# The first head-mixing sublayer as one block, with queries projected inside its loop

## What was changed

The three blocks before the loop, the issue of the loads and the loop itself become one block, so only waits between single engines are left. x is loaded first, in four parts, and the context once (before it was loaded twice). Queries are projected inside the loop, three tiles ahead, straight into the PSUM tile that the products read; their bias is a third matmul in place of VectorE's addition, and ScalarE copies them to `QX` where it copied from `QX` before. The transposes of the context are spread over eight rounds of the loop. GpSimd adds the output bias to x tile by tile, where VectorE did it in one operation. VectorE takes the rows' statistics of the new x inside the loop, so the next layer norm doesn't.

```diff
-def setup(k):
...
-            sp.dma_start(CX[:], ctx_v).then_inc(ctx_loaded, 16)
-            sp.dma_start(k.X[:], x_v).then_inc(loaded, 16)
...
-            for n in range(NG * NC):
...
-                    ins = pe.transpose(pt[:, n % 4, q * P:(q + 1) * P],
-                                       CX[:, g * GT + q, c * P:(c + 1) * P], k.ident[:])
...
-def row_statistics(v, rows, stats, work, stats_done, step, var_ready, root_ready):
+def row_statistics(v, rows, stats, work, stats_done, step, var_ready, root_ready, meanwhile=None):
...
+    if meanwhile is not None:
+        meanwhile()
     v.wait_ge(root_ready, 1)
...
-            layer_norm(k, "h")
...
-                v.tensor_tensor(k.X[:], k.X[:], bias[:].unsqueeze(1).broadcast_to([P, NT, D]), ALU.add).then_inc(summed, 1)
-                for t in range(NT):
-                    v.wait_ge(projected, t + 1)
-                    v.tensor_tensor(QX[:, t, :, :], pq[:, t % 4, 0:H * W17].rearrange("p (h w) -> p h w", w=W17),
-                                    M[:, 1, :].unsqueeze(1).broadcast_to([P, H, W17]), ALU.add).then_inc(kept, 1)
...
+            for g in range(NG):
+                sp.dma_start(k.X[:, g * GT:(g + 1) * GT, :], x_v[:, g * GT:(g + 1) * GT, :]).then_inc(x_in[g], 16)
+            sp.dma_start(WqT[:], by_column("Wq")).then_inc(qk_in, 16)
...
+            sp.dma_start(CT[:], ctx_v).then_inc(ctx_in, 16)
+            sp.dma_start(WvT[0:DK, :], by_column("Wv")).then_inc(v_in, 16)
...
+            sp.dma_start(Wo[:], inp["L0_xattn_Wo"].rearrange("(j p) d -> p j d", p=P)).then_inc(out_in, 16)
...
+            pool.wait_ge(ctx_in, 16)
+            pool_by_dim(pool, 0, 2)
+            for t in range(NT):
+                pool_products1(pool, t)
+                pool_by_dim(pool, 2 + 3 * t, 5 + 3 * t)
+                if t == 2:
...
+                    for u in range(3):
+                        pool_bias(pool, u)
+                elif t >= 3:
+                    pool_bias(pool, t)
+            pool_constants(pool)
...
+        @block.vector
+        def _(v):
+            for g in range(NG):
+                v.wait_ge(x_in[g], 16)
+                for t in range(g * GT, (g + 1) * GT):
+                    v.bn_stats(out=k.stats[:, t, :], in_=k.X[:, t, :]).then_inc(stats_done, 1)
+            v.wait_ge(stats_done, NT)
+            row_statistics(v, None, k.stats, work, stats_done, ln_step, var_ready, root_ready, lambda: dve_spread(v))
+            dve_rows(v, 0, GT)
+            dve_block_diagonal(v)
+            dve_rows(v, GT, 2 * GT)
+            dve_products1(v, 0)
+            dve_rows(v, 2 * GT, 3 * GT)
+            dve_spread_values(v)
+            dve_rows(v, 3 * GT, NT)
+            for t in range(NT):
+                dve_centre(v, t)
+                if t + 1 < NT:
+                    dve_products1(v, t + 1)
+                dve_mix(v, t)
                 if t == 0:
+                    dve_bias(v)
+                else:
+                    dve_add(v, t - 1)
                 if t >= 2:
+                    v.wait_ge(added, t - 1)
+                    k.tile_stats(v, t - 2)
...
+        def pe_query(pe, t):
+            pe.wait_ge(xn_copied, NC * (t // GT + 1))
+            if t >= 2:
+                pe.wait_ge(prod1_ready, t - 1)
+                pe.wait_ge(query_kept, t - 1)
+            out = up[:, t % 2, 0:H * W17]
+            for c in range(NC):
+                pe.matmul(out, k.XNT[:, c, t * P:(t + 1) * P], BD[:, c, :, :].rearrange("p h w -> p (h w)"),
+                          start=c == 0, stop=False)
+            pe.matmul(out, k.ident[:], M[:, 1, :].unsqueeze(1).broadcast_to([P, H, W17]),
+                      start=False, stop=True).then_inc(projected, 1)
...
+        def pe_context(pe, n):
...
+            for q in range(GT):
+                ins = pe.transpose(ctx_bank[:, q * P:(q + 1) * P], CT[:, g * GT + q, c * P:(c + 1) * P], k.ident[:])
+            ins.then_inc(ctx_turned, 1)
...
+            pe_rows(pe, 0)
+            pe.wait_ge(BD_ready, NC)
+            pe_query(pe, 0)
+            pe_query(pe, 1)
+            for g in range(1, NG):
+                pe_rows(pe, g)
+            pe_values(pe)
+            pe_scores(pe, 0)
+            pe_query(pe, 2)
+            pe_back(pe, 0)
+            for t in range(NT):
                 if t >= 1:
+                    pe_mix(pe, t - 1)
+                if t + 1 < NT:
+                    pe_scores(pe, t + 1)
+                if t + 3 < NT:
+                    pe_query(pe, t + 3)
                 if t >= 1:
+                    pe_project(pe, t - 1)
+                if t + 1 < NT:
+                    pe_back(pe, t + 1)
+                if 2 <= t < 2 + NG * NC:
+                    pe_context(pe, t - 2)
...
+        def act_query(act, t):
+            act.wait_ge(projected, t + 1)
+            act.copy(QX[:, t, :, :].rearrange("p h w -> p (h w)"), up[:, t % 2, 0:H * W17]).then_inc(query_kept, 1)
```

More of the change, by code:

```diff
@@ L344, in head_mix_attention @@
     NJ = H // 2
+    VH = 8
+    x_v = inp["x"].rearrange("b (t p) d -> p (b t) d", p=P)
+    ctx_v = inp["ctx_1024"].rearrange("b (t p) d -> p (b t) d", p=P)
+    col = lambda name: inp["L0_xattn_" + name].rearrange("(v a) -> v a", a=1)
+    by_column = lambda name: inp["L0_xattn_" + name].rearrange("i v -> v i")
+    k.expert_id = k.sbuf("expert_id", [P, 2, 8], FP32)
+    k.top_rows = k.sbuf("router_rows", [P, 3, NT], FP32)
+    k.before = k.sbuf("router_before", [P, P], BF16)
+    k.ones = k.sbuf("router_ones", [P, P], BF16)
+    ids = k.sbuf("expert_id_int", [P, 2, 8], I32)
+    x_in = [k.sem(f"h_x_in{g}") for g in range(NG)]
+    qk_in, v_in, out_in, ctx_in = (k.sem("h_" + s) for s in ("qk_in", "v_in", "out_in", "ctx_in"))
+    (cleared, ident_ready, own_step, ids_made, by_dim, biased, spread, folded, M_kept, BD_ready, summed, stats_done,
+     ln_step, var_ready, root_ready, xn_ready, xn_turned, xn_copied, projected, query_kept, ctx_turned, ctx_copied,
+     prod1_ready, prod1_rest, sumT, sumT_kept, back, centred, exp_done, prod2_ready, mixT, mixT_kept, projected2,
+     added, step) = (k.sem("h_" + s) for s in (
+         "cleared", "ident_ready", "own_step", "ids_made", "by_dim", "biased", "spread", "folded", "M_kept", "BD_ready",
+         "summed", "stats_done", "ln_step", "var_ready", "root_ready", "xn_ready", "xn_turned", "xn_copied",
+         "projected", "query_kept", "ctx_turned", "ctx_copied", "prod1_ready", "prod1_rest", "sumT", "sumT_kept",
+         "back", "centred", "exp_done", "prod2_ready", "mixT", "mixT_kept", "projected2", "added", "step"))
     with ExitStack() as es:
@@ L348, in head_mix_attention @@
         CI = k.sbuf("h_CI", [P, NT, HD, H], FP32, es)
+        XN = k.sbuf("h_xn", [P, NT, D], FP32, es)
+        work = k.sbuf("h_ln_work", [P, 6, NT], FP32, es)
+        mean, var, root, rstd = (work[:, j, :] for j in range(4))
         WF = k.sbuf("h_WF", [P, NC, D], FP32, es)
         bias = k.sbuf("h_bias", [P, D], FP32, es)
[L351 to L374, removed]
[L375 to L445 removed]
@@ new lines, in head_mix_attention @@
+        WqT = k.sbuf("h_WqT", [DK, HD], FP32, es)
+        WqR = k.sbuf("h_WqR", [DK, 8, HD], FP32, es)
+        WkT = k.sbuf("h_WkT", [DK, W17], FP32, es)
+        bq = k.sbuf("h_bq", [DK, 1], FP32, es)
+        bqR = k.sbuf("h_bqR", [DK, P], FP32, es)
+        WvT = k.sbuf("h_WvT", [P, HD], FP32, es)
+        WvD = k.sbuf("h_WvD", [P, 2, HD], FP32, es)
+        bv = k.sbuf("h_bv", [P, 1], FP32, es)
+        bvR = k.sbuf("h_bvR", [P, P], FP32, es)
+        bo = k.sbuf("h_bo", [P, D], FP32, es)
@@ new lines, in head_mix_attention @@
+        Wo = k.sbuf("h_Wo", [P, NJ, D], FP32, es)
+        own = k.sbuf("h_own", [P, NC, H], FP32, es)
+        M = k.sbuf("h_M", [P, 2, W17], FP32, es)
+        BD = k.sbuf("h_BD", [P, NC, H, W17], FP32, es)
+        prod1 = k.sbuf("h_prod1", [P, 2, HD, H * H], FP32, es)
+        prod2 = k.sbuf("h_prod2", [P, 2, H, H * HD], FP32, es)
+        ST = k.sbuf("h_ST", [P, 2, NC * P], FP32, es)
+        sc = k.sbuf("h_sc", [P, 2, H, H], FP32, es)
+        rows = k.sbuf("h_rows", [P, 2, 2, H], FP32, es)
@@ new lines, in over_heads, with by_heads, pool_products1 @@
+        def over_heads(x, i0, i1):
+            return x[:, i0:i1, :].unsqueeze(2).broadcast_to([P, i1 - i0, H, H])
+        def by_heads(x, i0, i1):
+            return x[:, :, i0:i1].rearrange("p h i -> p i h").unsqueeze(3).broadcast_to([P, i1 - i0, H, H])
+        def pool_products1(pool, t):
+            pool.wait_ge(query_kept, t + 1)
+            pool.wait_ge(by_dim, t + 1)
+            if t >= 2:
+                pool.wait_ge(sumT, t - 1)
+            pool.tensor_tensor(prod1[:, t % 2, VH:HD, :].rearrange("p i (h g) -> p i h g", h=H),
+                               by_heads(QX[:, t, :, :], VH, HD), over_heads(CI[:, t, :, :], VH, HD),
+                               ALU.mult).then_inc(prod1_rest, 1)
@@ new lines, in pool_bias, with pool_by_dim, pool_constants @@
+        def pool_bias(pool, t):
```

(232 more changed lines are left out.)

291 lines of the change are left out of this document (55 added, 236 removed).

## The computation

```python
def _layernorm(x, axis=-1, eps=1e-05):
    m = jnp.mean(x, axis=axis, keepdims=True)
    v = jnp.var(x, axis=axis, keepdims=True)
    return (x - m) / jnp.sqrt(v + eps)
...
        Qr = Q.reshape(B, L, H, HEAD_DIM)
        Kr = K.reshape(B, L, H, HEAD_DIM)
        Vr = V.reshape(B, L, H, HEAD_DIM)
        Q_ = Qr @ Wq + bq
        K_ = Kr @ Wk + bk
        V_ = Vr @ Wv + bv
        scores = jnp.einsum('blhk,blgk->blhg', Q_, K_) / jnp.sqrt(jnp.float32(D_K))
        attn = jax.nn.softmax(scores, axis=-1)
        x = jnp.einsum('blhg,blgv->blhv', attn, V_)
        x = x.reshape(B, L, H * D_V)
        return x @ Wo + bo
```

## The kernel as it stood

| Kernel before | value |
|---|---|
| time, median of 3 | 2153.92 us |
| profiled execution, its own time | 2151.34 us |
| its span | 2149.6 us |
| PE (matmul) busy | 1624.2 us, 76% |
| DVE (VectorE) busy | 1088.7 us, 51% |
| ACT (ScalarE) busy | 685.7 us, 32% |
| POOL (GpSimd) busy | 391.5 us, 18% |
| first score transpose of the head-mixing loop | starts at 74.43 us |
| last addition to x of the head-mixing loop | starts at 227.29 us |

### Profiler output for the unedited kernel

The page is one execution under the profiler, slowest core; times in us unless marked ns, Lnnn a source line. Parts: engine busy times, 40 slices in busy tenths (PEclk is TensorE's granted clock), DMA queues, the critical chain, the costliest instruction groups (busy, mean ns, idle before and its releaser), DMA issues. The chain is left out here.

```text
span 2149.6 us, 23921 instructions
## 1 busy us (share of the span) xinstructions
PE 1624.2 (76%) x7999; PEld 991.7 (46%) x8004; DVE 1088.7 (51%) x1979; ACT 685.7 (32%) x1178; POOL 391.5 (18%) x402
## 2 busy tenths in 40 slices
PE   4799359678887269999572999957998753069997
PEld 3799328552223236665440222335555533046665
DVE  3799656469993431112642888734222465720011
ACT  2111250226774542222240466524222321012221
POOL 2343030122000044111412000000000520023332
PEclk7999779888999579999895899988999885579999
DMA  4000100000001711111347121020000306004441
GB/s 140 1 1 1 42 0 0 23 1 1 1 1 26 250 42 46 44 44 39 89 159 199 31 60 45 2 54 1 1 0 0 103 20 177 0 23 115 117 117 20
DMA packets 109051, 109.48 MB, mean 51 GB/s; under 512 B 35393, under 2 KB 90497, under 8 KB 108705
## 3 DMA queue, kind: packets, MB, share of 16 engines
q1 hardware_dynamic: 99184, 90.37, 13.9%
q0 software_dynamic: 9776, 17.93, 3.7%
HBM read 79.67 MB, written 28.31 MB: 50 GB/s over the span
## 5 line engine op out<-in xcount | busy, mean ns | idle before, releaser
L861 ACT ACTIVATE m_PT<-m_pst 128x1024 f32<-128x1024 f32 x128 | 127.8, 1023 | 123.0 <-PE m_pst L802 123.0
L886 DVE TENSOR_REDUCE m_m<-m_ring 128x1 f32<-128x512 f32 x256 | 157.2, 680 | 16.5 <-PE m_ring L755 14.3
L1157 DVE TENSOR_REDUCE r_mx<-r_ring 128x2 f32<-128x1024 f32 x128 | 151.6, 1217 | 11.3 <-PE r_ring L1035 8.8
L1133 ACT ACTIVATE r_PT<-r_pst 128x512 f32<-128x512 f32 x256 | 136.1, 606 | 66.5 <-PE r_pst L1081 66.4
L755 PE MATMUL m_ring<-m_KA,m_QA 97*128 97x512 bf16 x256 | 95.2, 421 | 55.6 <-DMA m_QA<-m_ones 45.7
L3138 DVE TENSOR_TENSOR ee_y<-ee_py,e_b 128x256 f32<-128x256 f32 x32 | 13.6, 424 | 217.8 <-PE ee_py L3080 217.8
L2277 DVE TENSOR_TENSOR ce_av<-ce_gl,ce_pu 128x512 f32<-128x512 f32 x40 | 27.5, 687 | 182.7 <-ACT ce_gl L2245 182.7
L3070 PE MATMUL ee_ps<-ee_xgT,e_W 128*128 128x512 f32 x256 | 113.1, 600 | 0.9 <-ACT ee_xgT L3108 0.9
L3080 PE MATMUL ee_py<-e_W,ee_hid 128*128 128x256 f32 x512 | 112.6, 381 | 1.2 <-ACT ee_hid L3116 0.8
L3080 PEld LDWEIGHTS ee_py<-e_W,ee_hid 128*128 128x128 f32 x512 | 96.6, 190 | 16.4 <-issue 1.8
L2647 POOL COPY s_qT<-XNT 128x256 f32 x16 | 6.3, 396 | 517.0 <-DMA s_beta<-in_L_xattn_beta_dram 517.0
(11 more groups left out here) (671 smaller groups left out, 3335.3 us busy)
## 6 DMA issues: line engine op xcount, KB each, us to landing
e_W<-in_L_ffn_W_dram SPq DMA_DIRECT2D x16, 1024.0 KB, 9.0
m_q_rows<-m_pieces SPq DMA_DIRECT2D x24, 256.0 KB
m_k_rows<-m_pieces SPq DMA_DIRECT2D x24, 256.0 KB
m_QA<-m_q_rows SPq DMA_DIRECT2D x16, 384.0 KB
m_KA<-m_k_rows SPq DMA_DIRECT2D x16, 384.0 KB
c_results_by_slot<-ce_ys SPq DMA_DIRECT2D x40, 128.0 KB, 1.7
c_Wg<-in_L_ffn_Wg_dram SPq DMA_DIRECT2D x1, 4096.0 KB, 14.8
c_Wu<-in_L_ffn_Wu_dram SPq DMA_DIRECT2D x1, 4096.0 KB, 25.1
```

Source lines behind the costliest of these rows:

```text
L861: act.activation(PT[:, p, j, :, :].rearrange("p a s -> p (a s)"), pst[:, n % 2, :], ACT.Exp, scale=0.25).then_inc(exp_done, 1)
L886: v.tensor_reduce(m[:, Q % 2, n % 4, n // 4:n // 4 + 1], bank(at), AX.X, ALU.max).then_inc(ring_free, 1)
L1133: act.activation(PT[:, kc, j, :], pst[:, n % 3, :], ACT.Exp, scale=0.25).then_inc(exp_done, 1)
L1157: v.tensor_reduce(mx[:, Q % 2, qt, 2 * pair:2 * pair + 2], ring[:, at % 2, :, :], AX.X, ALU.max).then_inc(place_free, 1)
```

## Measured

The kernel now needs 1.0% less time.

The changed kernel took 2131.01 us (median of four, 2129.49 to 2133.51) against 2153.54 us before: a ratio of 0.9898, with a 95% interval of 0.9884 to 0.9913. The profiled execution took 2131.66 us, with a span of 2129.9 us.

A forecast was written before the change was run, and what follows sets the result against it. Transfers, barriers and serial blocks were taken to bound the start, TensorE and VectorE at once the loop; 39 us saved ahead, less 23 in the loop, plus 4.7 after, gave 21 saved: 2132 us, range 2122 to 2143 (8 in 10).

The forecast's parts named there:

- The start of the first scores: Ahead of the loop: first scores estimated at about 35 us instead of 74.43, 39 us earlier.
- GpSimd's added work fits into its idle time: GpSimd: its added work was to fit into its idle time, 12 us of 20.
- The order of the loads: Ahead of the loop: with x first, VectorE's statistics (5.33 us) begin some 9 us earlier than at 14.66.
- The loop: forecast 23 us more: Inside the loop: added queries, context transposes and statistics land on a full TensorE and cost 23 us together.
- a query of three matmuls: TensorE in the loop: 0.47 us a matmul, with the bias matmul 1.4 us a tile.
- a round's four context transposes: TensorE in the loop: four at 3.71/32 us each make 0.46 us in eight rounds, 3.7 us.
- 0.1 us free in a round: TensorE in the loop: about 0.1 us of slack against 1.4 us of query work a tile.
- The 13 rounds with a query: In the loop: 13 rounds cost 1.3 us more each, 17 us.
- The query put between the first scores and their return: At the loop's start: the query of tile 2 placed there adds 1.4 us.
- The next layer norm: forecast 4.7 us less: After the loop: the next layer norm loses 5.33 us of statistics, less 0.7 us for the last two tiles.
- The sum: Whole kernel: 39 less 23 plus 4.7 is 21 us saved, about 2132 us.

## Afterwards

### Why the prediction was right, and where two of its terms missed

**The main cause.** The kernel became 22.5 us faster (2153.54 to 2131.01 us) because the work ahead of the loop over the tiles no longer runs as a row of blocks with a barrier after each. The first scores (the first work of the loop on TensorE) start at 41.60 us in place of 74.43, 32.8 us earlier. The loop gives 17.8 us of it back, because TensorE now carries the query projections and the context transposes there, and the next layer norm needs 4.4 us less. Those three make 19.3 us, all of the 19.7 us by which the profiled executions differ but for 0.4; the 3 us more between the medians are spread of the runs.

**One block, not the queries in the loop, is what gains.** The prediction put the gain ahead of the loop and the loss inside it, and that held. With all 16 queries projected ahead of the loop, and the one block kept, the kernel took 2130.63 us, the same as with them inside: the first scores came 11.4 us later and the loop was 13.7 us shorter.

**Where the 32.8 us come from.** By position in the two traces they have three parts. VectorE's statistics of x end at 11.31 us in place of 19.99, 8.7 us earlier. The layer norm's next operation on VectorE follows at once, where before it started 10.48 us after them, 10.4 us saved. In that gap the program finished the transposes of the context (1 us), made small tables and issued eleven loads (22.76 to 30.02 us), in blocks of their own with barriers; from 21 us on neither VectorE nor TensorE did anything in it. From there the first scores start 30.3 us later in place of 44.0, 13.7 us saved, of which 11.4 us are queries that only moved into the loop. One block with the barriers put back was not tried, so the part of the barriers and serial blocks is read from the traces and not tested by a run.

**The start of the first scores: forecast 39 us earlier, measured 32.8. This term failed.** The prediction named 35 us as the start; it counted VectorE's rows at their own length. In the trace they stand behind GpSimd: VectorE's copy of 64x16 elements starts 0.26 us after a GpSimd product, takes 3.66 us and ends with it, at 31.64 and 31.62 us. With GpSimd held back until VectorE's rows were normalised, the same copy took 0.17 us, the first scores started at 36.19 us, and the kernel took 2126.27 us. That is 5.4 of the 6.6 us by which 35 was missed; the other 1.2 us are open. The prediction had taken GpSimd's own idle time as the test of whether its work is free ("GpSimd's added work fits into its idle time"); nothing contradicts that in the loop, but it does not hold ahead of it. The Trainium skill, "SBUF — State Buffer", section "Who interferes with whom", says that GpSimd and VectorE share a pair of ports that is locked for a whole instruction, and that copies and scalar operations of VectorE may need it; 3.66 against 0.17 us agrees with that.

**The order of the loads.** The prediction had the statistics start about 9 us earlier than at 14.66 us; they started at 4.85. With the context put ahead of x again they started at 10.49 us, the first scores at 47.30, and the kernel took 2137.47 us. In the kernel before, loading x first ended the statistics 5.7 us earlier but moved the first scores by 0.4 us the wrong way: VectorE then stood 16.74 us at the barrier in place of 10.48. So some 6 us of the gain are the order's, and only as there is no barrier behind it.

**The loop: forecast 23 us more, measured 17.8. This term was too large.** The prices of the added work were right: 1.38 us for a query of three matmuls (1.4 forecast), 0.44 us for a round's four context transposes (0.46). The slack was not. The prediction took TensorE as full, with 0.1 us free in a round, because it was busy 19.75 us of 20. A round of 8.86 us became 9.89 us with 1.38 us of work put in, so 0.35 us had been free. The trace of the kernel before showed it in another row: in every full round TensorE's weight loads waited 0.32 us for VectorE's products. So the loop before was set by VectorE, and not by both engines at once as the prediction had it. After the change TensorE alone sets the rounds with a query: with the bias matmul left out such a round took 9.43 us, 0.46 us less, the whole price of the matmul. The rounds without a query are VectorE's still, as its statistics cost time there: the second of them took 9.19 us with the statistics, and 8.87 us with the statistics left to the next layer norm.

The 13 rounds with a query cost 13.0 us more in place of 17 (twelve of them 1.03 us each, the first 0.7). The query put between the first scores and their return cost 0.7 us in place of 1.4, and the context transposes 3.5 in place of 3.7. Those three are 4.8 of the 4.9 us by which the term, 22.7 us before rounding, was too large. Two things that the prediction did not count cancel. The first scores took 3.66 us where they had taken 5.12: TensorE came to them from other work and at a granted clock of 1.00, where before it had waited 4.90 us and the clock was 0.50. The loop's last sum took 5.13 us where its counterpart had taken 3.71: the granted clock was 0.50 there, and 1.00 before.

"Perfetto Trace Analysis" in the Trainium skill, section "Identifying Performance Opportunities", warns that matmul busy time is not a good measure of how close TensorE is to its limit. The warning holds here, but not the reason given there, that pipelined instructions look smaller in the trace: the row looked fuller (19.75 of 20) than it was (0.35 us free in 8.86, 4%).

**The next layer norm: forecast 4.7 us less, measured 4.4.** With the statistics left to it, the rounds of the loop with a query stayed at 10.33 us, the next sublayer came 4.4 us later and the kernel took 2136.20 us. VectorE's extra work in the loop is free as long as TensorE is the limit.

**The sum.** Its terms make 21 us, so 2133 us rather than the 2132 that were written; 2131.01 us were measured. It came so close by luck, because the two misses, 6 us too much ahead of the loop and 5 us too much inside it, cancelled. That the gain lies ahead of the loop and the loss in it held; the two sizes did not, nor did the picture of a TensorE that was already full.

### What to carry to other kernels

Moving work from a serial start into a loop pays only if the loop's limiting engine has room; here the projections cost about as much inside as outside, and the gain was in letting the start overlap. An earlier load was worth nothing here ahead of a barrier and its full length ahead of plain waits. Where VectorE is on the path, ask also what GpSimd runs beside it: its idle time doesn't tell what its work costs VectorE. To see whether an engine is full, look for the wait that comes back in every round, and not at its busy share alone.

### What the runs showed of the hardware that was not expected

- A copy of 64x16 elements on VectorE took 3.66 us beside a GpSimd product of 3.90 us, and 0.17 us without it. Four normalised rows took 3.64 us beside GpSimd's work and 1.38 us without. Not every VectorE operation is held up so: VectorE's own product of 128x2048 elements, with one operand in PSUM, took 2.29 us beside a GpSimd product (they started at 22.06 and 22.04 us), and 2.28 us at 190.13 us, where GpSimd did nothing.
- A TensorE row at 19.75 us of 20 still had 0.35 us free in a round of 8.86 us. A row at 20.00 of 20 doesn't tell either: it read so in the changed kernel, where nothing was free, and also with all queries projected ahead of the loop, where a round of 9.19 us held some 8.95 us of work (10.33 less 1.38 for the query). The weight loads' row hardly tells them apart (19.06 us of 20 before, 19.21 after, 19.05 with the queries ahead).
- The same 32 accumulating transposes took 3.66 to 3.71 us at a granted clock of 1.00, and 5.12 to 5.38 us where it had fallen (to 0.50 in two of the stretches shown above). The loop's last sum began after a wait of TensorE in every kernel. Before the change the wait was 1.91 us and the clock stayed at 1.00; with the statistics left to the next layer norm it was also 1.91 us, but the clock read 0.60 and 0.55 in the two stretches of 2 us behind it, and the sum took 5.38 us. So the length of that wait alone doesn't decide it, and what does is open.
